# A decoder layer: the self-attention's maxima one unit later, and the last cross-attention tiles summed on TensorE

**Profiler page.** One profiled execution on the slowest core, in us unless ns is written; L12 is line 12 of the kernel. 1 busy time (PEld: TensorE's weight loads), 2 busy tenths in 40 slices (PEclk: granted clock), 3 DMA queues, 4 the chain that ended last, 5 costly groups with the idle time before them and its releaser, 6 DMA issues.

```text
span 891.8 us, 14922 instructions
## 1 busy us (share of the span) xinstructions
PE 711.6 (80%) x5099; PEld 478.1 (54%) x5099; DVE 658.0 (74%) x1204; ACT 398.4 (45%) x754; POOL 520.7 (58%) x434
## 2 busy tenths in 40 slices
PE   3649899989898989998999899989998998350023
PEld 2436565755575556565766566656665654240023
DVE  3434455447677988888688968798779797989983
ACT  4114455355535554545554565456544555410201
POOL 5000000033767696759765976688677977957971
PEclk9768999999999999898999999999999998775555
DMA  6956556766665656565755675566466601100000
GB/s 179 112 75 95 73 81 80 115 78 91 79 111 78 93 80 109 78 101 78 123 77 71 106 124 72 76 106 101 65 85 108 103 7 31 36 6 29 0 24 24
DMA packets 47927, 70.46 MB, mean 79 GB/s; under 512 B 4849, under 2 KB 22530, under 8 KB 47874
## 3 DMA queue, kind: packets, MB, share of 16 engines
q1 hardware_dynamic: 46850, 69.52, 52.0%
q10 hardware_dynamic: 1024, 0.26, 0.1%
HBM read 14.98 MB, written 4.19 MB: 21 GB/s over the span
## 4 chain that ended last, share of the span: by engine, by line
PE 43%; DMA 24%; DVE 20%; issue 6%; POOL 3%; ACT 2%; SPq 2%; DVEq 0%; ACTq 0%; POOLq 0%
DMA stack_k<-k_lo 24%; PE misc L426 22%; PE max_bank L426 7%; PE acc_bank L426 6%; PE exp_bank L426 6%; DVE head_out L899 4%; DVE head_scores L899 2%; DVE neg_max L894 2%; DVE ln_raw L872 2%; DVE x L999 2%; POOL prod L1161 2%; SPq L373 2%; DVE prod L306 1%; PE sum_bank L426 1%; DVE k_lo L955 1%
## 5 line engine op out<-in xcount | busy, mean ns | idle before, releaser
L717 ACT ACTIVATE probs<-exp_bank 128x512 f32<-128x512 f32 x320 | 188.3, 591 | 165.5 <-PE exp_bank L426 158.4
L894 DVE TENSOR_REDUCE neg_max<-max_bank 128x1 f32<-128x512 f32 (+1 forms) x192 | 130.9, 685 | 158.7 <-PE max_bank L426 153.0
L1161 POOL TENSOR_TENSOR prod<-head_probs,ctx_sb 128x256 f32<-128x256 f32 (+3 forms) x128 | 234.9, 1866 | 20.9 <-DVE head_out L899 18.8
L426 PE MATMUL max_bank<-stack_k,stack_q 96*128 96x384 f32 (+3 forms) x512 | 160.5, 375 | 56.4 <-DMA stack_k<-k_lo 49.8
L306 POOL TENSOR_TENSOR prod<-x1n,ctx_sb 128x256 f32<-128x256 f32 (+2 forms) x112 | 174.1, 1584 | 4.3 <-ACT x1n L669 4.3
L426 PE MATMUL acc_bank<-probs,values 128*32 128x512 f32 (+3 forms) x1024 | 159.9, 455 | 2.5 <-ACT log_sum L732 1.9
L426 PE MATMUL sum_bank<-probs,ones 128*32 128x512 f32 (+3 forms) x1024 | 157.7, 446 | 0.0
L426 PE MATMUL exp_bank<-stack_q,stack_k 97*128 97x384 f32 (+3 forms) x512 | 153.2, 362 | 4.4 <-ACT probs L717 2.8
L1094 POOL TENSOR_TENSOR ln_var<-ln_mv,eps 128x4 f32<-128x4 f32 x24 | 5.1, 214 | 216.4 <-DVE ln_mv L880 216.4
L426 PEld LDWEIGHTS max_bank<-stack_k,stack_q 96*128 96x128 f32 x512 | 89.2, 205 | 64.8 <-DMA stack_k<-k_lo 38.2
L426 PEld LDWEIGHTS exp_bank<-stack_q,stack_k 97*128 97x128 f32 x512 | 85.1, 196 | 60.8 <-ACT probs L717 28.5
(11 more groups left out here) (116 smaller groups left out, 1277.5 us busy)
## 6 DMA issues: line engine op xcount, KB each, us to landing
stack_q<-q_hi SPq DMA_DIRECT2D x64, 256.0 KB, 5.6
stack_k<-k_hi SPq DMA_DIRECT2D x64, 256.0 KB, 9.5
stack_q<-q_lo SPq DMA_DIRECT2D x32, 256.0 KB, 7.0
stack_k<-k_lo SPq DMA_DIRECT2D x32, 256.0 KB, 10.7
x_in<-in_x SPq DMA_DIRECT2D x8, 512.0 KB, 5.5
ctx_sb<-in_ctx SPq DMA_DIRECT2D x32, 128.0 KB, 3.6
x<-in_x SPq DMA_DIRECT2D x8, 512.0 KB, 10.1
out<-y_sb SPq DMA_DIRECT2D x8, 512.0 KB, 3.2
```

The costliest lines, as they stand in the source:

```text
L426: return nc.tensor.matmul(*args, **kw)
L717: nc.scalar.activation(probs[:, (UNITS * g + n) % PTR, :], exp_bank[n % 2][:, :], ACT.Exp, scale=SCALE).then_inc(exp_done, 1)
L894: vec.tensor_reduce(o, v, axis=AX_X, op=ALU.max, negate=True).then_inc(max_taken, 1)
L1161: last = gp.tensor_tensor(pv_prod[:, COFF[j]:COFF[j + 1]].rearrange("p (q d k) -> p q d k", q=4, k=keys), head_probs[:, 4 * j:4 * j + 4, N ...
```

**Old kernel.**

| what | value |
|---|---|
| median of the runs | 886.82 us |
| profiled execution, its span | 893.62 us, 891.8 us |
| TensorE, VectorE, GpSimd, ScalarE busy | 80%, 74%, 58%, 45% |
| 700 to 737 us, inside the loop: TensorE busy, granted clock | 33.23 of 37 us, 1.00 |
| 737 to 764 us, groups (7, 2) and (7, 3) | VectorE busy 22.56, GpSimd 20.81 of 27 us |
| chain that ended last, copies into stack_k | 24% of the span |

**Task.**

```python
q, k, v = proj(Wq), proj(Wk), proj(Wv)            # (8, 16, 512, 32)
scores = (q_r @ k_r.T + q_i @ k_i.T) / sqrt(16)   # causal, 512 x 512 per head
x = x + (softmax(scores) @ v) @ Wo
# cross-attention: per token, 16 x 16 scores, causal over heads
scores = einsum('bsqd,bskd->bsqk', qh, kh) / sqrt(16)
x = x + einsum('bsqk,bskd->bsqd', softmax(scores), vh)
x = x + (ln(x) @ int4(kernel) + bias + (ln(x) @ a) @ b)
```

**Patch.** Stage B's unit n runs in the slot of unit n + 1; its last unit runs in slot 0 of the next group, and the transposition of the maxima moves to the end of slot 1 there. Late now begins with group (8, 0). A late tile's score products are all made by VectorE, laid out so that one element d of all 160 head pairs lies together; TensorE adds the sixteen such rows, with the mask, in a bank of PSUM by multiplying with the identity. The value products are laid out by key, VectorE makes the first two blocks of keys and GpSimd the last two, and TensorE adds them in another bank. ScalarE's copy of the maxima now stands behind the two exponentials of its slot.

```diff
+    SHIFT = 1
+        def max_unit(i, g, n):
+            st = stages(i, g)
+            group, unit = (st["B"], n - SHIFT) if n >= SHIFT else (st["M"], n + UNITS - SHIFT)
+            return (group[1], unit) if group else None
-        LATE_VECTOR, LATE_POOL = (3, 0), (1, 2)
-        FIRST_LATE = NG * N_BATCH - 2
+        FIRST_LATE = NG * N_BATCH
+        LATE_VECTOR, LATE_POOL = (0, 1), (2, 3)
+        def late_score_products(engine, t):
+            by_dim = qk_prod[:, :].rearrange("p (d r) -> p d r", d=HD)
+            for j in range(CHUNKS):
+                keys = 4 * (j + 1)
+                last = engine.tensor_tensor(
+                    by_dim[:, :, COFF[j] // HD:COFF[j + 1] // HD].rearrange("p d (q k) -> p d q k", q=4),
+                    x1n[:, t, 4 * j * HD:4 * (j + 1) * HD].rearrange("p (q d o) -> p d q o", d=HD, o=1)
+                    .to_broadcast([P, HD, 4, keys]),
+                    ctx_sb[:, t, 0:keys * HD].rearrange("p (o k d) -> p d o k", o=1, d=HD)
+                    .to_broadcast([P, HD, 4, keys]), ALU.mult)
+        def late_value_products(engine, t, blocks):
+            for j in blocks:
+                queries = NH - 4 * j
+                last = engine.tensor_tensor(
+                    pv_prod[:, KOFF[j]:KOFF[j + 1]].rearrange("p (k q d) -> p k q d", k=4, d=HD),
...
+            def late_score_sums(i, g):
+                pe.wait_ge(hqk_prod, n_late_qk.up())
+                if was_late(i, g):
+                    pe.wait_ge(h_shifted, n_late_qk.now(1))
+                for j in range(CHUNKS):
+                    mm(late_score_bank[:, COFF[j] // HD:COFF[j + 1] // HD], ident_b[:, :],
+                       head_mask[:, 4 * j:4 * j + 4, 0:4 * (j + 1)], start=(j == 0), stop=False, skip_group_check=True)
+                pairs = COFF[-1] // HD
+                for d in range(HD):
+                    last = mm(late_score_bank[:, 0:pairs], ident[:, :], qk_prod[:, d * pairs:(d + 1) * pairs],
+                              start=False, stop=(d == HD - 1), skip_group_check=True)
+                last.then_inc(hqk_sum, 1)
+            def late_value_sums(i, g):
...
+                for j in range(CHUNKS):
+                    width = (NH - 4 * j) * HD
+                    for k in range(4):
+                        last = mm(late_value_bank[:, C - width:C], ident[:, :],
+                                  pv_prod[:, KOFF[j] + k * width:KOFF[j] + (k + 1) * width],
+                                  start=(j == 0 and k == 0), stop=(j == CHUNKS - 1 and k == 3), skip_group_check=True)
+                last.then_inc(hpv_sum, 1)
 # TensorE, slot n
-                        if st["M"] and n == 1:
+                        if st["M"] and n == 1 and i < 0:
...
-                        if st["B"]:
-                            if n == 0:
+                        taken = max_unit(i, g, n)
+                        if taken:
+                            slot, unit = taken
+                            if unit == 0:
                                 pe.wait_ge(stacked, n_stack.up(16 * STACK_DMAS))
...
+                        if st["M"] and n == 1 and i >= 0:
+                            turn_maxima(st["M"][1])
                         if st["A"] and n in (1, 2) and (i, g) != FIRST_PASS:
```

More of the change, by code:

```diff
@@ L212, in decoder_layer @@
         sum_bank = psum("sum_bank", [P, T])
+        late_score_bank, late_value_bank = exp_bank
         w_loaded, wo_loaded, small_loaded = sem("w_loaded"), sem("wo_loaded"), sem("small_loaded")
@@ L242, in decoder_layer @@
                                                   sem("hpv_sum"), sem("h_out"))
-        hpv_first = sem("hpv_first")
+        late_pv = sem("late_pv")
         x2_ready, x1_kept, yb_ready = sem("x2_ready"), sem("x1_kept"), sem("yb_ready")
@@ L300, in was_late, with late_before @@
             return NG * i + g > FIRST_LATE
+        def late_before(i, g):
+            return NG * i + g - FIRST_LATE
+        LATE_VECTOR, LATE_POOL = (0, 1), (2, 3)
+        KOFF = [16 * HD * 4 * j - 4 * 4 * HD * (j * (j - 1) // 2) for j in range(CHUNKS + 1)]
+        assert KOFF[-1] == COFF[-1]
+        def late_score_products(engine, t):
[8 more added lines that the diff above has]
+                    .to_broadcast([P, HD, 4, keys]), ALU.mult)
+            return last
+        def late_value_products(engine, t, blocks):
[3 more added lines that the diff above has]
+                    pv_prod[:, KOFF[j]:KOFF[j + 1]].rearrange("p (k q d) -> p k q d", k=4, d=HD),
+                    head_probs[:, 4 * j:NH, 4 * j:4 * j + 4].rearrange("p q k -> p k q")[:, :, :, None]
+                    .to_broadcast([P, 4, queries, HD]),
+                    ctx_sb[:, t, 4 * j * HD:4 * (j + 1) * HD].rearrange("p (k o d) -> p k o d", o=1, d=HD)
+                    .to_broadcast([P, 4, queries, HD]), ALU.mult)
+            return last
         def score_products(engine, t, chunks):
@@ L365, in body @@
                         wait_apart(sp, const_ready, (hpv_prod, n_pv.up() - NT))
+                        if late(i, g):
+                            wait(sp, late_pv, late_before(i, g))
                         sp.dma_start(ctx_sb[:, g, :], ctx_t[b - 1, :, g, :]).then_inc(ctx_loaded[g], 16)
@@ L410, in _ @@
             n_acc, n_attn = turn.count(NG), turn.count(NG)
+            n_late_qk, n_late_pv = turn.count(NT), turn.count(NT)
             def take(bank, reader, count):
@@ L532, in attend, with turn_maxima @@
                 last.then_inc(pv_done, len(units))
+            def turn_maxima(slot):
+                pe.wait_ge(max_ready, n_max_ready.up())
+                bank = take(0, max_row_ready, r_row)
+                nc.tensor.transpose(bank[0:G * NT, 0:P],
+                                    neg_max[:, slot % 2, :, :].rearrange("p h t -> p (h t)"),
+                                    ident[:, :]).then_inc(max_psum, 1)
+            def late_score_sums(i, g):
[11 more added lines that the diff above has]
+            def late_value_sums(i, g):
+                pe.wait_ge(hpv_prod, n_late_pv.up())
+                pe.wait_ge(late_pv, late_before(i, g))
+                pe.wait_ge(x2_ready, n_late_pv.now(1))
+                for j in range(CHUNKS):
[5 more added lines that the diff above has]
+                last.then_inc(hpv_sum, 1)
             def output_projection(half):
@@ L559, in body @@
                     st = stages(i, g)
+                    scored, attended, added = tiles(i, g)
+                    if scored and not late(i, g):
+                        n_late_qk.up()
+                    if added and not was_late(i, g):
+                        n_late_pv.up()
                     first_tile = UNITS * g
@@ L589, in body @@
                                    True, exp_scored)
-                        if st["B"]:
-                            if n == 0:
+                        taken = max_unit(i, g, n)
+                        if taken:
+                            slot, unit = taken
+                            if unit == 0:
                                 pe.wait_ge(stacked, n_stack.up(16 * STACK_DMAS))
                             wait(pe, max_taken, n_max_bank.up() - 2)
-                            scores(max_bank[n % 2], QUERY_UNITS[n], stack_q, stack_k, st["B"][1], STACK,
+                            scores(max_bank[unit % 2], QUERY_UNITS[unit], stack_q, stack_k, slot, STACK,
                                    False, max_scored)
@@ L609, in body @@
                             output_projection(1)
+                        if added and was_late(i, g) and n == 1:
+                            late_value_sums(i, g)
+                        if scored and late(i, g) and n == 4:
+                            if not was_late(i, g):
+                                pe.wait_ge(exp_done, UNITS * NG * N_BATCH)
+                            late_score_sums(i, g)
+                        if st["M"] and n == 1 and i >= 0:
+                            turn_maxima(st["M"][1])
                         if st["A"] and n in (1, 2) and (i, g) != FIRST_PASS:
@@ L704, in body @@
                     for n in range(UNITS):
[L705 to L712, removed]
                         if st["C"]:
@@ L723, in body @@
                                 act.wait_ge(hpv_prod, n_shift.now(1))
+                                act.wait_ge(late_pv, late_before(i, g))
                             src = late_scores if was_late(i, g) else head_probs[:, :, :]
@@ L732, in body @@
                             nc.scalar.activation(log_sum[:, :], sum_bank[:, :], ACT.Ln).then_inc(acc_saved, 1)
+                        if st["M"] and n == 1:
+                            m_slot = st["M"][1]
+                            act.wait_ge(max_psum, n_row.up())
+                            wait(act, max_stacked, n_row_free.up(16) - 32)
+                            copy(max_row[:, m_slot % 2, :], misc[0][0:G * NT, 0:P]).then_inc(max_row_ready, 1)
+                            wait_apart(act, const_ready, (max_row_ready, n_row.now()))
```

(74 more changed lines are left out.)

**Predicted.** The prediction took TensorE to set the loop's pace and VectorE to be full past the last exponential. Its terms, -15 -26 -4 +6 = -39 us, gave 848 us; it predicted 850 us, 826 to 877.

**Outcome.** Run time went down by 3.7%.

The kernel after takes 854.11 us (median of 10 runs, 850.53 to 857.99), the kernel before beside it 887.56 us: ratio 0.9625, with a 95% interval of 0.959 to 0.9659. The profiled execution after takes 862.5 us with a span of 860.7 us, 8 us over its median; that of before was 6.8 us over its median of the first three runs. Medians here are of all runs, ratios and intervals of the fast ones alone, those within 1.5% of the fastest of their kernel, so the two can differ.

What follows compares the result with a forecast made beforehand.

Steps and rivals of the forecast that it cites:

- The wait for stack_k goes: In the loop, TensorE's 49.8 us of waits for the last copy into stack_k should mostly vanish: about -35 us.
- The new wait for the row of maxima: In the loop, the query projection must wait for ScalarE's copy of the row: 0.7 us in 29 groups, +20 us.
- The loop as a whole: In the loop, less waiting for stack_k and a new wait for ScalarE's copy together net -15 us.
- The late tiles at 11 us each: Past the last exponential, six tiles between the value sums take about 11 us each, not 15.3: -26 us.
- The last value sum, -4 us: At the tail's end, the last value sum no longer waits for GpSimd's four chunks: -4 us.
- Two tiles back on GpSimd, +6 us: Two tiles return to GpSimd, 7.4 us of value products each on a queue taking 13.5 us per tile: +6 us.
- The way to slower, at 905 us: TensorE's clock stays low in the tail, sums take 18 us per tile, the new loop wait eats the shift's gain; slower 0.07.

**Why the prediction was right, and for other reasons than it gave.**

The time was forecast well, at 850 us against 854.11 us measured, and as faster. That the number is so close is luck: two steps missed by about as much in opposite directions, the loop by some 15 us and the late tiles by some 20 us. The main cause of the gain is the maxima running one unit later in the loop, which gives the last copy into stack_k one more unit of time. With the shift alone in the kernel before, the time is 856.39 us against 885.93 us; with the late tiles alone it is 882.06 us, no clear gain. Where TensorE waits for the copies one slot earlier again, and all else is as after, it is 907.76 us.

- **The wait for stack_k goes.** A unit of other work was to stand ahead of it. Forecast -35 us; measured 49.8 to 15.7 us in the trace after, and to 18.4 us with the shift alone. This step was right in mechanism and size.
- **The new wait for the row of maxima.** The query projection was to wait for ScalarE's copy, 0.7 us in 29 groups, 20 us. It came, in exactly 29 groups, at 0.41 us: 11.9 us. The mechanism was right; the term was mis-sized.
- **The loop as a whole.** Forecast -15 us, called the less certain half; with the shift alone the kernel takes 30 us less. The step that failed is that the loop's sum counted waits alone, and one of them at 20 us in place of 11.9. Between the first and the last of 29 copies into stack_k, the trace with the shift alone takes 27.5 us less than the trace with the new late tiles alone, whose loop is not shifted. TensorE's idle time fell by 17.9 us, but its busy time for as many records fell too, from 574.83 to 565.21 us, at a clock of 1.00 in place of 0.97. In the kernel before the clock falls behind a long wait, as two stretches show (length, PE busy, then the other engines, clock, DMA):

```profile
232.00:236.00 4.00, 1.05 (x6) 0.91 (x7) 0.94 (x4) 0.58 (x1) 3.47 (x5) 0.94 0.54 66
236.00:240.00 4.00, 4.00 (x31) 3.02 (x30) 3.88 (x6) 1.00 (x3) 3.25 (x2) 0.63 0.01 2
...
280.00:284.00 4.00, 1.36 (x8) 1.21 (x9) 1.54 (x4) 0.50 (x1) 3.32 (x5) 0.92 0.44 67
284.00:288.00 4.00, 4.00 (x30) 2.70 (x29) 3.61 (x6) 1.17 (x3) 4.00 (x3) 0.66 0.01 2
```

  A stretch in which TensorE works for 1.05 of 4 us is followed by one in which it is fully busy at 0.63. The wait is paid twice. The Trainium skill says in "TensorE: Matmul & The Clock Gate", Part 1, that the throttled clock is the default and that activity releases it; the trace agrees.
- **The late tiles at 11 us each.** Forecast -26 us, from 15.3 to 11 us for each of six tiles; measured 79.9 to 76.7 us over five, so some 4 us over six. This is the step that failed in the tail. VectorE's work was sized well: 10 to 11 us per tile forecast, 66.71 us over the six tiles of the stretch, 11.1 us each. So was TensorE's: 8.8 us forecast for 10,240 columns, 4.59 us for the score sums plus 4.92 us for the value sums measured. So was its clock, 0.94. But the period of a tile was taken as the busier engine's time. The tile goes through the engines in turn: 1.0 us of maxima and subtraction, 4.7 us of products on VectorE, 4.7 us of sums on TensorE, and between these the feed-forward layer and normalisation of other sequences, in program order. The tiles come every 15.3 us, 16.0 before. VectorE is idle for 22.3 of the 89 us of these tiles, a quarter. That the steps in a row set the period is read from the chain of one trace; no run changed their order by itself.
- **The last value sum, -4 us.** It no longer waits for four chunks of GpSimd's products. From the last tile's maxima to its last addition it is 13.9 us before (858.63 to 872.52) and 12.1 us after (829.54 to 841.60): -1.8 us.
- **Two tiles back on GpSimd, +6 us.** The kernel before with the later start alone took 892.65 us against 885.93 us, with a ratio of 1.0035, about 3 us, and an interval across 1; its trace shows about 4 us. Whether it costs anything is not settled. The forecast took 13.5 us per tile for GpSimd's queue, half of a stretch of 27 us; GpSimd was busy for 20.81 us of it, 10.4 us per tile.
- **The way to slower, at 905 us.** It needed a low clock in the tail and a new wait that eats the gain of the shift. Neither came: the clock was 0.94 there, and the wait 11.9 us.

**What to carry to other kernels.**

Where the pacing engine stands at a transfer that is always a little late, look for work that needs nothing from it and put it ahead of the wait: one unit took over 60% off waits of 50 us in all here. Count the clock with it, for in this loop 17.9 us less of idle time came with 9.6 us less of busy time. When work moves to an idle engine, add up the steps that one tile must pass in order before taking the busiest engine's time as the period: VectorE's load fell from nearly full to three quarters here, and the period by 4%.

**What the runs showed that was not expected.**

- Reading with a step of 64 bytes was dear on both engines. VectorE's 2,560 products take 4.7 us with one operand and the order of the loops turned so (1.84 ns each), and 3.0 us with the elements side by side (1.18 ns). TensorE's 32 records of 160 columns take 8.91 us from every sixteenth float and 4.59 us from neighbours. The Trainium skill says in "Advanced Engine Details and Errata", SBUF Cachelines, that accesses which stay within a 16-byte line run at full speed and those that don't pay; these two pairs agree with it.
- A small DMA got slow beside large ones: the same 8 KB on ScalarE's queue land after 1.8 us when issued ahead of the stack copies and after 9.8 us among them.
- The loop's gain is uneven. Over four groups that follow each other the copies into stack_k are 26.4, 21.6, 18.8 and 21.8 us apart before, and 27.0, 18.4, 19.5 and 18.6 us after: two groups of four take all of it, the others none.
